# Layer 1 on tiles of 128 tokens as the stationary side, weights moving, adapters of four batches packed, act turned by VectorE and DRAM

## The chip, the cores and the metric

The kernel runs on one core of one Trainium2 chip. The metric is the device time of one execution in microseconds (us); lower is better. The engines are TensorE (PE; its weight loads are listed apart as PEld), VectorE (DVE), ScalarE (ACT), GpSimd (POOL) and SyncE (SP). SP, ACT and POOL also issue transfers; all of them run on the same 16 DMA engines.

## The reference, cut to what matters

The input x is 128 batches of 32 tokens with 512 features, float32. Layer 0 is a linear layer with a mixture of 8 low-rank experts, the best two per token; layer 1 is a gated MLP of hidden size 1376 whose three matrices each carry a rank-16 adapter, chosen per batch out of 16. Both add to x.

```python
# layer 0: language_ids = itok_B_0_7, one of 8 experts per batch gets a bias
base = einsum('btd,od->bto', x, W)
h = einsum('btd,erd->bter', x, A)
x = x + base + 2.0 * einsum('bter,bte,eor->bto', h, gates, B)

# layer 1: lora_indices = itok_B_2_6, one adapter per batch of 32 tokens
def lora_add(base, inp, A, B):
    t = einsum('bri,bni->bnr', A[0][lora_indices], inp)
    return base + einsum('bor,bnr->bno', B[0][lora_indices], t) * 0.5
gate = lora_add(einsum('bnh,fh->bnf', x, W_gate), x, A_gate, B_gate)
up   = lora_add(einsum('bnh,fh->bnf', x, W_up),   x, A_up,   B_up)
act  = silu(gate) * up
x = x + lora_add(einsum('bnf,hf->bnh', act, W_down), act, A_down, B_down)
```

Each product must keep more than one float32r factor gives, so every operand is split in two float32r parts, hi (a cast on ACT) and lo (x - hi on DVE), and a product is three matmuls: hi*hi, hi*lo, lo*hi.

## The kernel before

Features stand on the partitions and tokens on the free side (xT, outT). The 4096 tokens are cut into 8 chunks of 512 (`NCH`, `N`). Layer 0 runs over all chunks and leaves x1 in DRAM (`x1_scratch`), then layer 1 runs over all chunks. The order on each engine is written by hand and held together by counting semaphores.

Layer 0, one chunk: PE sums the router logits, h, and the base product; DVE computes the gates in a chain of small operations that ends in `gate_rows` (L508); PE turns the gates (L656) just before the last quarter of the base product; DVE multiplies them into h (`hg_sb`, L515), ACT and DVE split it (L339, L433), and PE adds the expert product. DVE is idle between `gate_rows` and `hg_sb`.

Layer 1, one chunk: for each of 11 blocks f of 128 hidden units PE holds weights stationary and moves 512 tokens. `base_gu` makes gate and up (12 matmuls each, L611 to L613), `lora_gu` adds the adapter part, `down` makes the block's share of the output. An adapter holds for 32 tokens only, so the adapters of 8 batches stand side by side in 128 rows and each half of a chunk (256 tokens, 8 batches) is a matmul of its own; the low-rank result is masked with `own`, so that each batch meets its own 16 rows. Weights (`w1_sb`, kept in SBUF as float32) and adapters are split again for every chunk (`his` L306, `los` L437). The adapters of a chunk are gathered from DRAM by SP.

```python
def down(c, f):
    w = (dn0, dn1)[(f + 1) % 2]
    for h in range(2):
        at = D + h * P
        mm = product(aux[:, half(h)], both(w, slice(at, at + P)), both((h1_hi, h1_lo), f % 2, half(h)), ...)
    for m in range(KD):
        mm = product(acc[:, m], both(w, slice(m * P, (m + 1) * P)), both((h1_hi, h1_lo), f % 2), f == 0, False)
```

## Time and profile before

| | |
|---|---|
| time, median of 3 runs | 1152.07 us (1151.83 to 1153.06) |
| the profiled execution: span | 1150.2 us |
| around its span, to the median | 1.9 us |
| PE busy | 1140.2 us, 99%, 6032 matmuls |
| DVE busy | 548.8 us, 48% |
| ACT busy | 409.7 us, 36% |
| granted TensorE clock | 1.00 throughout |
| DMA | 100.13 MB, 87 GB/s |
| layer 1 starts on PE at | 165.69 us |

The profiled execution has no time of its own beside its span; the three timed runs have a median of 1152.07 us, and 1.9 us of it lie outside the span. A busy PE is not a PE at its peak: matmul records overlap, so the pace is read from the distance between starts, not from a duration.

### The profile page before, as it was taken

Reading aid. Unit: us, or ns where it says so; the run is one execution under the profiler, and the core shown is the slowest. Engines: PE = TensorE matmul, PEld = TensorE weight load, DVE = VectorE, ACT = ScalarE, POOL = GpSimd, SP = SyncE. Lnnn points to the kernel's source line nnn. Section 1 sums busy time; section 2 is a strip of 40 time slices with the busy share of each in tenths; the row PEclk is TensorE's granted clock in tenths of the full one; section 3 lists DMA queues with packets and bytes.
Section 4 is the critical chain, followed back from the end, with each engine's and each line's share of the span. In section 5 each row is a group of like instructions: output and inputs, shape, how many; then the busy total and the mean of one; then the engine's idle time right before and its main releaser. Section 6 shows DMA issues by size and latency. Waiting matters only on the chain.

```text
span 1150.2 us, 18703 instructions
## 1 busy us (share of the span) xinstructions
PE 1140.2 (99%) x6032; PEld 979.7 (85%) x6032; DVE 548.8 (48%) x865; ACT 409.7 (36%) x681; POOL 20.2 (2%) x39
## 2 busy tenths in 40 slices
PE   8999999999999999999999999999999999999998
PEld 6787888888888898889888888888888988888887
DVE  5545465345543464445444453456334643454443
ACT  3121235334333343333433343343333433334331
POOL 3000000000000000000000000000000000000000
PEclk9999999999999999999999999999999999999999
DMA  9744333023402232113311340234021321132000
GB/s 351 255 159 152 113 108 103 19 65 87 145 22 65 57 98 87 50 53 105 101 41 45 93 137 18 64 84 144 25 59 52 97 93 53 50 94 82 19 1 37
DMA packets 77138, 100.13 MB, mean 87 GB/s; under 512 B 15634, under 2 KB 48403, under 8 KB 76947
## 3 DMA queue, kind: packets, MB, share of 16 engines
q1 hardware_dynamic: 71410, 75.07, 22.4%
q0 software_dynamic: 5664, 24.38, 5.4%
q8 instruction: 20, 0.33, 0.1%
q14 instruction: 44, 0.35, 0.1%
HBM read 82.61 MB, written 16.78 MB: 86 GB/s over the span
## 4 chain that ended last, share of the span: by engine, by line
PE 99%; DMA 0%; DVE 0%; SPq 0%; ACT 0%; issue 0%
PE rot L611 20%; PE rot L612 20%; PE rot L613 20%; PE acc L611 11%; PE acc L612 11%; PE acc L613 11%; PE aux L613 2%; PE aux L612 2%; PE aux L611 2%; PE rot L625 1%; PE rot L626 1%; DMA x_in<-xT 0%; PE rot L656 0%; DVE x_lo L433 0%; PE aux L645 0%; SPq L191 0%
## 5 line engine op out<-in xcount | busy, mean ns | idle before, releaser
L611 PE MATMUL rot<-x_hi,gu_hi 128*128 128x512 f32 (+1 forms) x800 | 302.4, 378 | 1.2 <-DVE dn_lo L437 1.2
L612 PE MATMUL rot<-x_lo,gu_hi 128*128 128x512 f32 (+1 forms) x800 | 302.2, 378 | 0.0
L613 PE MATMUL rot<-x_hi,gu_lo 128*128 128x512 f32 (+1 forms) x800 | 301.0, 376 | 0.0
L564 DVE TENSOR_TENSOR silu<-silu,rot 128x512 f32<-128x512 f32 x88 | 60.6, 688 | 365.4 <-PE rot L613 365.4
L613 PEld LDWEIGHTS rot<-x_hi,gu_lo 128*128 128x128 f32 x800 | 150.6, 188 | 28.3
L611 PEld LDWEIGHTS rot<-x_hi,gu_hi 128*128 128x128 f32 x800 | 150.9, 189 | 26.8 <-issue 1.6
L612 PEld LDWEIGHTS rot<-x_lo,gu_hi 128*128 128x128 f32 x800 | 151.0, 189 | 24.1
L393 ACT CAST h_hi<-silu 128x512 fp32r<-128x512 f32 x88 | 54.5, 620 | 292.3 <-DVE silu L564 292.3
L611 PE MATMUL acc<-h_hi,dn_hi 128*128 128x512 f32 x352 | 138.1, 392 | 0.0
L612 PE MATMUL acc<-h_lo,dn_hi 128*128 128x512 f32 x352 | 138.0, 392 | 0.0
L437 DVE TENSOR_TENSOR gu_lo<-w_sb,gu_hi 128x1024 fp32r<-128x1024 f32 x88 | 107.8, 1225 | 61.1 <-ACT gu_hi L306 61.1
L613 PE MATMUL acc<-h_hi,dn_lo 128*128 128x512 f32 x352 | 136.9, 389 | 0.0
L385 ACT ACTIVATE silu<-rot 128x512 f32<-128x512 f32 x88 | 52.5, 597 | 223.9 <-PE rot L613 223.9
L613 PE MATMUL rot<-t_hi,gu_lo 128*128 128x256 f32 x352 | 99.6, 283 | 0.0
L612 PE MATMUL rot<-t_lo,gu_hi 128*128 128x256 f32 x352 | 99.5, 283 | 0.0
L611 PE MATMUL rot<-t_hi,gu_hi 128*128 128x256 f32 x352 | 98.7, 280 | 0.0
L433 DVE TENSOR_TENSOR h_lo<-silu,h_hi 128x512 fp32r<-128x512 f32 x96 | 66.5, 693 | 66.3 <-ACT h_hi L393 60.8
L306 ACT CAST gu_hi<-w_sb 128x1024 fp32r<-128x1024 f32 x88 | 92.0, 1046 | 3.5 <-DVE y_out L529 3.5
L613 PEld LDWEIGHTS acc<-h_hi,dn_lo 128*128 128x128 f32 x352 | 66.1, 188 | 14.5
L611 PEld LDWEIGHTS acc<-h_hi,dn_hi 128*128 128x128 f32 x352 | 66.5, 189 | 11.5
L612 PEld LDWEIGHTS acc<-h_lo,dn_hi 128*128 128x128 f32 x352 | 66.4, 189 | 10.4
L611 PEld LDWEIGHTS rot<-t_hi,gu_hi 128*128 128x128 f32 x352 | 66.9, 190 | 6.5
(118 smaller groups left out, 1518.4 us busy)
## 6 DMA issues: line engine op xcount, KB each, us to landing
bgu_sb<-bgu SPq DMA_DIRECT2D x384, 48.0 KB, 1.9
adn_sb<-adn SPq DMA_DIRECT2D x128, 88.0 KB, 2.0
w_sb<-w POOLq DMA_DIRECT2D x11, 768.0 KB, 12.7
agu_sb<-agu SPq DMA_DIRECT2D x128, 64.0 KB, 1.8
x_scratch<-y_out POOLq DMA_DIRECT2D x8, 1024.0 KB, 8.5
x_in<-x_scratch SPq DMA_DIRECT2D x8, 1024.0 KB, 8.1
y_out<-x_scratch SPq DMA_DIRECT2D x8, 1024.0 KB, 5.4
x_in<-xT SPq DMA_DIRECT2D x7, 1024.0 KB, 6.1
```

Of the source, the lines that this page charges most:

```text
L306: ins = nc.scalar.copy(hi, src)
L385: nc.scalar.activation(silu[:, f % 2], rot[:, (2 * f + 2) % 3, :], ACT.Silu).then_inc(silu_done, 1)
L393: nc.scalar.copy(h1_hi[:, f % 2], silu[:, f % 2]).then_inc(h1_hi_done, 1)
L433: nc.vector.tensor_tensor(out, x, hi.bitcast(F32), ALU.subtract).then_inc(done, 1)
L437: ins = nc.vector.tensor_tensor(low, src, hi.bitcast(F32), ALU.subtract)
L564: nc.vector.tensor_tensor(s, s, rot[:, (2 * f + 3) % 3, :], ALU.mult).then_inc(h1_done, 1)
L611: nc.tensor.matmul(out, wh, xh, start=first, stop=False, skip_group_check=True)
L612: nc.tensor.matmul(out, wh, xl, start=False, stop=False, skip_group_check=True)
L613: return nc.tensor.matmul(out, wl, xh, start=False, stop=last, skip_group_check=True)
L625: nc.tensor.matmul(rot[:, 1, :], wr_both[:, k], x_hi[:, k], start=(k == 0), stop=False)
L626: mm = nc.tensor.matmul(rot[:, 1, :], wr_both[:, k], x_lo[:, k], start=False, stop=(k == KD - 1))
```

## The change

Layer 0 keeps its products. Layer 1 is written anew, over 32 tiles of 128 tokens (`NT`). In `wide` and `down` the tokens' activations are the stationary 128x128 side and the weights move, in blocks of hidden units `FN` = 384, 512 and 480 columns (`FO`). The hi and lo parts of gate and up weights (`wg_hi`, `wg_lo`) and of down (`wd`) are made once and stay in SBUF. The splitting of gate/up weights and of all adapters is done in 25 pieces (`PIECES`) during layer 0, four per chunk (`PER_CHUNK`), through two staging buffers (`stage`, filled by POOL). Pieces of gate/up weights stay in SBUF; the split adapters go to DRAM (`store_piece`, on SP), since each tile gathers its own. A tile has four batches. Four adapters with hi and lo fill the 128 rows of `b_sb` (4 x 2 x 16), so one matmul with `st` (hi or lo of the low-rank result, masked and turned by DVE in `turn_t`, held twice over hi and lo rows) serves all of them. The down adapters are 64 more columns beside the 512 of W_down (`DW` = 576, moved as two halves of 288, `DH`); `gather_adn` writes them into `wd`, 16 columns at a time. The tokens come out of `wide` on the partitions, while `down` contracts over hidden units, so act has to be turned: DVE turns blocks of 32x32 (`hidden`), ACT stores the tile to DRAM and loads it back in another order (`store_and_turn`), and ACT and DVE split it. x1 is turned the same way for the residual. Work is laid out in slots: slot i does `wide` of tile i and `down` of tile i-2; slots 0 and 1 have no `down`, slots 32 and 33 nothing else.

```diff
+NT = TOK // P
+FO, FN = (0, 384, 896), (384, 512, 480)
+DW = D + BPT * R1
+DH = DW // 2
+PER_CHUNK = 4
@@ SP
+            def store_piece(n):
+                sp.wait_ge(split_lo_done, n + 1)
...
+                elif kind == "bdn":
+                    for e in range(E1):
...
+                        for low in range(2):
+                            sp.dma_start(bd_dram[at:at + R1], ...).then_inc(done, 16)
+                else:
+                    for e in range(8):
+                        for low in range(2):
+                            sp.dma_start(b_dram[fb][at:at + R1], ...).then_inc(done, 16)
+            def gather_adn(named):
+                for b, e in enumerate(named):
+                    sp.dma_start(wd[:, :, D + R1 * b:D + R1 * b + R1].bitcast(F32),
+                                 adn_dram[bass.ds(e, 1)].rearrange("e p (f r) -> (e p) f r", r=R1)).then_inc(adn_landed, 16)
@@ ACT
+            def split_hi(n):
+                act.wait_ge(stage_landed[n % 2], 16 * (n // 2) + 16)
+                after(act, parts_stored[n % 2], 16 * stored_before(n))
...
+            def store_and_turn(i):
+                act.wait_ge(y_turned, NB * i + NB)
+                act.dma_start(act_dram, y[:].rearrange("p q f b -> p (q f b)")).then_inc(y_stored, 16)
+                act.wait_ge(y_stored, 16 * i + 16)
+                after(act, z_lo_done, i)
+                turned = act_dram.rearrange("(g a) (q c) -> q a g c", g=BPT, q=4)
+                for q in range(4):
+                    act.dma_start(z[SEQ * q:SEQ * q + SEQ].rearrange("a g f b -> a g (f b)"), turned[q]).then_inc(z_landed, 16)
+            def slot(i, s, at):
+                if at >= 1 and has(at, -1):
+                    store_and_turn(i - 1)
+                if has(at, 1):
+                    tile_hi(i + 1, 1 - s)
+                if has(at, 0):
+                    silu(i, s, 0)
...
+                if at >= 1 and has(at, -1):
+                    split_act(i - 1)
@@ DVE, layer 0, between gate_rows and hg_sb
+                for n in pieces_of(c):
+                    split_lo(n)
@@ DVE, layer 1
+            def slot(i, s, at):
+                if has(at, 0):
+                    turn_t(i)
+                if has(at, 1):
+                    tile_lo(i + 1, 1 - s)
+                if at >= 2:
+                    turn_td(i - 2, banks)
+                if has(at, 0):
+                    hidden(i, s, 0)
...
@@ PE
+            def wide(i, s, fb, g, summed):
+                for k in range(KD):
+                    product(bank, (xs[s][0][:, k], xs[s][1][:, k]), (wg_hi[:, k, cols], wg_lo[:, k, cols]), k == 0, False)
+                if fb == 0 and g == 0:
+                    pe.wait_ge(t_lo_done, i + 1)
+                if g == 0:
+                    pe.wait_ge(b_landed[fb], 64 * i + 64)
+                nc.tensor.matmul(bank, st[:, 0, g], b_sb[:, cols], start=False, stop=False, skip_group_check=True)
+                nc.tensor.matmul(bank, st[:, 1, g], b_sb[:, cols], start=False, stop=True, ...).then_inc(summed, 1)
+            def down(i, banks):
+                pe.wait_ge(adn_landed, 64 * i + 64)
+                pe.wait_ge(z_lo_done, i + 1)
+                for f in range(NF):
+                    for part, w in ((z_hi, 2 * f), (z_hi, 2 * f + 1), (z_lo, 2 * f)):
+                        for h in range(2):
+                            mm = nc.tensor.matmul(banks[h], part[:, f], wd[:, w, h * DH:(h + 1) * DH], ...)
```

**PE, layer 1.** Before, at the end of a block f of layer 1: the adapter part in halves of 256 tokens (t is the masked low-rank result), then the down adapter part into `aux` and the down product.

```order
L611 MATMUL rot<-t_hi,gu_hi 128x256
L612 MATMUL rot<-t_lo,gu_hi 128x256
L613 MATMUL rot<-t_hi,gu_lo 128x256
L611 MATMUL aux<-h_hi,dn_hi 128x256
L612 MATMUL aux<-h_lo,dn_hi 128x256
L613 MATMUL aux<-h_hi,dn_lo 128x256
L611 MATMUL acc<-h_hi,dn_hi 128x512
```

After, from the end of the low-rank product of a tile (`xs` are the two parts of x1) over the start of `down` into `wide`, whose adapter part is two matmuls per bank:

```order
L800 MATMUL rot<-a_sb,xs_hi 128x256
L800 MATMUL rot<-a_sb,xs_lo 128x256
...
L825 MATMUL acc<-wd,z_hi 128x288 x4
L825 MATMUL acc<-wd,z_lo 128x288 x2
...
L735 MATMUL rot<-wg_hi,xs_hi 128x384
L736 MATMUL rot<-wg_lo,xs_hi 128x384
L737 MATMUL rot<-wg_hi,xs_lo 128x384
...
L815 MATMUL rot<-b_sb,st 128x384
L816 MATMUL rot<-b_sb,st 128x384
```

The moving side went from tokens (512 or 256) to weights (288 to 512), and the adapter part from three matmuls per half to two over the whole block.

**ACT, layer 1.** Before, the steady part of a chunk: per block a silu, the split of act, and the splits of weights and adapters.

```order
L385 ACTIVATE silu<-rot 128x512
L393 CAST h_hi<-silu 128x512
L306 CAST gu_hi<-w_sb 128x1024
L306 CAST gu_hi<-bgu_sb 128x512
L306 CAST dn_hi<-w_sb 128x512
L306 CAST dn_hi<-adn_sb 128x256
```

After, one slot (y is act turned in blocks by DVE, z what comes back from DRAM):

```order
L485 DMA act_scratch<-y 128x1408
L490 DMA z<-act_scratch 32x4x352 x4
L454 CAST xs_hi<-xt_in 128x512
L481 ACTIVATE s_sb<-rot 128x384
L496 CAST z_hi<-z 128x4x11x32
L481 ACTIVATE s_sb<-aux 128x512
L481 ACTIVATE s_sb<-rot 128x480
```

Weight splits have left layer 1; two transfers, of which the second waits for the first, stand ahead of the slot's other ACT work.

**SP, layer 0.** Before, SP issued one load of x per chunk and some gathers there. After, from the load of chunk 5 on (`parts` are the split adapters):

```order
L223 DMA adn_scratch<-parts 128x4x352 x2
L230 DMA bd_scratch<-parts 16x512 x32
L235 DMA b_scratch<-parts 16x768 x16
L211 DMA x_in<-xT 128x4x512
L235 DMA b_scratch<-parts 16x1024 x16
L235 DMA b_scratch<-parts 16x960 x16
L235 DMA b_scratch<-parts 16x768 x16
L235 DMA b_scratch<-parts 16x1024 x16
```

The 112 small stores here (L230, L235), and 16 more behind them, are new on this queue.

## Rows read from the trace of the kernel before

**Rows 1.** The page's busy times: us, share of the span, instructions.

```profile
PE 1140.2 (99%) x6032; PEld 979.7 (85%) x6032; DVE 548.8 (48%) x865; ACT 409.7 (36%) x681; POOL 20.2 (2%) x39
```

**Rows 2.** The page's chain that ended last, by engine.

```profile
PE 99%; DMA 0%; DVE 0%; SPq 0%; ACT 0%; issue 0%
```

**Rows 3.** Windows: a chunk of layer 0, layer 1, a chunk of it.

```profile
52.40:71.90 19.50, 19.50 (x89) 15.63 (x88) 10.01 (x26) 4.20 (x8) 0.75 (x1) 1.00 0.44 149
167.60:1148.00 980.40, 979.36 (x5314) 851.43 (x5313) 459.03 (x659) 367.12 (x603) 6.03 (x8) 1.00 0.23 69
420.00:542.60 122.60, 122.60 (x667) 106.65 (x667) 57.85 (x84) 46.22 (x76) 0.74 (x2) 1.00 0.25 74
```

**Rows 4.** Timeline of PE in layer 1: start us, us, instruction; 12 matmuls between neighbours.

```profile
335.66 0.40 PE L611 MATMUL rot<-x_hi,gu_hi 128*128 128x512 f32 x1
...
338.41 0.28 PE L611 MATMUL rot<-t_hi,gu_hi 128*128 128x256 f32 x1
...
339.84 0.40 PE L611 MATMUL acc<-h_hi,dn_hi 128*128 128x512 f32 x1
```

**Rows 5.** Timeline of DVE, ACT and PE in a chunk of layer 0.

```profile
55.49 0.43 DVE L508 TENSOR_SCALAR gate_rows<-ex 128x512 f32<-128x512 f32 x1
61.41 0.69 DVE L515 TENSOR_TENSOR hg_sb<-h_sb,rot 128x512 f32<-128x512 f32 x1 [5.48 <-PE rot L656]
62.78 0.69 DVE L433 TENSOR_TENSOR hg_lo<-hg_sb,hg_hi 128x512 fp32r<-128x512 f32 x1 [0.69 <-ACT hg_hi L339]
...
62.13 0.62 ACT L339 CAST hg_hi<-hg_sb 128x512 fp32r<-128x512 f32 x1 [8.54 <-DVE hg_sb L515]
...
63.99 0.39 PE L611 MATMUL acc<-hg_hi,b_hi 128*128 128x512 f32 x1
```

**Rows 6.** The page's groups: the splits of 1024 columns, count, busy us, mean ns.

```profile
L437 DVE TENSOR_TENSOR gu_lo<-w_sb,gu_hi 128x1024 fp32r<-128x1024 f32 x88 | 107.8, 1225 | 61.1 <-ACT gu_hi L306 61.1
L306 ACT CAST gu_hi<-w_sb 128x1024 fp32r<-128x1024 f32 x88 | 92.0, 1046 | 3.5 <-DVE y_out L529 3.5
```

**Rows 7.** DMA issues: count, KB each, median us from issue to landing.

```profile
w_sb<-w POOLq DMA_DIRECT2D x11, 768.0 KB, 12.7
x_scratch<-y_out POOLq DMA_DIRECT2D x8, 1024.0 KB, 8.5
outT<-y_out POOLq DMA_DIRECT2D x7, 1024.0 KB, 4.6
outT<-y_out SPq DMA_DIRECT2D x4, 256.0 KB, 2.1
```

**Rows 8.** SP's timeline: fixed and register-addressed transfers, merged with their count.

```profile
1.83 1.37 SPq L191 DMA_DIRECT2D x_in<-xT  x3
...
352.65 8.96 SPq L174 DMA_DIRECT2D agu_sb<-agu  x16
```

**Rows 9.** DVE's timeline, small operations of the gate chain.

```profile
52.24 0.19 DVE L480 TENSOR_REDUCE top<-logit 128x4 f32<-128x32 f32 x1
52.35 0.41 DVE L484 TENSOR_TENSOR above<-logit 128x256 f32<-128x256 f32 x1
```

**Rows 10.** The page's DMA queues (packets, MB, share), and the window of 16 gathers of agu.

```profile
q1 hardware_dynamic: 71410, 75.07, 22.4%
q0 software_dynamic: 5664, 24.38, 5.4%
...
352.60:361.60 9.00, 9.00 (x50) 7.79 (x49) 3.56 (x6) 2.29 (x5) 0.00 (x0) 1.00 0.37 103
```

**Rows 11.** Timelines at the start of layer 1 and at the end.

```profile
165.69 0.36 PE L611 MATMUL rot<-x_hi,gu_hi 128*128 128x256 f32 x1 [1.17 <-DVE dn_lo L437]
...
174.78 1.28 ACT L385 ACT_TABLE_LOAD   x1
...
1146.68 0.28 PE L613 MATMUL acc<-h_hi,bd_lo 128*128 128x256 f32 x1
...
1145.62 2.42 SPq L246 DMA_DIRECT2D outT<-y_out  x4
```

More of the change, by code:

```diff
@@ new lines, in build, with pieces_of, slots, has @@
+        block = ctx.enter_context(nc.Block())
+        def pieces_of(c):
+            return range(min(PER_CHUNK * c, NP), min(PER_CHUNK * (c + 1), NP))
+        def slots(eng, slot):
+            for i in range(4):
+                slot(i, i % 2, i)
+            with eng.Fori(2, NT // 2 - 1) as j:
+                slot(2 * j, 0, 4)
+                slot(2 * j + 1, 1, 4)
+            for i in range(NT - 2, NT + 2):
+                slot(i, i % 2, i)
+        def has(at, d):
+            return 0 <= at + d < NT
@@ L200, in _ @@
             sp.dma_start(b0_sb[:], b0).then_inc(b0_landed, 16)
[L201 removed]
+            load_x(1)
             sp.dma_start(adapter_sb[:], adapter).then_inc(adapter_landed, 16)
[L203 to L211 removed]
@@ L249, in _ @@
+            slots(sp, slot)
         @block.gpsimd
@@ L423, in _, with silu @@
-            layer1_chunk(0)
-            with act.Fori(1, NCH - 1) as c:
-                layer1_chunk(c)
-            layer1_chunk(NCH - 1, last=True)
+            act.wait_ge(xt_landed, 16)
+            nc.scalar.copy(xs[0][0][:], xt_in[:]).then_inc(xs_hi_done, 1)
+            def silu(i, s, fb):
+                n, par = NB * i + fb, (s + fb) % 2
+                act.wait_ge(gate_summed, n + 1)
+                after(act, y_turned, n - 1)
+                nc.scalar.activation(s_sb[par][:, 0:FN[fb]], gate_ps[par][:, 0:FN[fb]], ACT.Silu).then_inc(silu_done, 1)
@@ L428, in _ @@
+            slots(act, slot)
         @block.vector
@@ L606, in _ @@
+            slots(dve, slot)
         @block.tensor
@@ L630, in _ @@
             router(0)
-            def layer0_chunk(i, j, last=False):
-                c = 2 * i + j
-                first = isinstance(c, int) and c == 0
-                if first:
+            for c in range(NCH):
+                if c == 0:
                     pe.wait_ge(w0_lo_done, 2)
@@ L760, in _, with low_rank @@
-            layer1_chunk(0)
-            with pe.Fori(1, NCH - 1) as c:
-                layer1_chunk(c)
-            layer1_chunk(NCH - 1, last=True)
+            pe.wait_ge(split_lo_done, N_WGU)
+            def low_rank(i, s):
+                pe.wait_ge(a_landed, 64 * i + 64)
+                pe.wait_ge(xs_lo_done, i + 1)
+                after(pe, t_masked, i)
+                for k in range(KD):
+                    ranks = a_sb[:, :, 4 * R1 * k:4 * R1 * (k + 1)]
+                    for part in range(2):
+                        mm = nc.tensor.matmul(t_ps, xs[s][part][:, k], ranks, start=(k == 0 and part == 0),
+                                              stop=(k == KD - 1 and part == 1), skip_group_check=True)
+                mm.then_inc(t_summed, 1)
@@ new lines, in slot @@
+            def slot(i, s, at):
+                banks = last_ps if at == NT + 1 else down_ps
+                if has(at, 0):
+                    low_rank(i, s)
+                if at >= 2:
+                    if at == 2:
+                        pe.wait_ge(wd_lo_done, 6)
+                    if at < NT + 1:
+                        after(pe, out_added, 2 * (i - 2))
+                    down(i - 2, banks)
+                if has(at, 0):
+                    for fb in range(NB):
+                        after(pe, silu_done, NB * i + fb - 1)
+                        wide(i, s, fb, 0, gate_summed)
+                        if at == 0 and fb == 1:
+                            pe.wait_ge(x1_ready, KD * NCH)
+                        after(pe, h1_done, NB * i + fb - 1)
+                        wide(i, s, fb, 1, up_summed)
+                        if fb == 0 and at >= 2:
+                            low_rank_out(i - 2, banks)
+                else:
+                    low_rank_out(i - 2, banks)
@@ L766 @@
+            slots(pe, slot)
 def kernel(x, itok_B_0_7, itok_B_2_6, L0_cond_W, L0_cond_Wr, L0_cond_A, L0_cond_B, L1_cond_W_gate, L1_cond_W_up,
```

808 lines of the change are left out of this document (401 added, 407 removed).

## The prediction

> **What bounds the kernel now.** I read the busy times first: PE is busy 99% of the span, DVE 48%, ACT 36% [rows 1]. A busy share alone says little, so the chain that ended last is next: 99% of it is PE [rows 2]. Then windows of one chunk each: a chunk of layer 1 takes 122.6 us with PE busy throughout at a granted clock of 1.00 (2.4 GHz), a chunk of layer 0 19.5 us likewise; DMA engines are busy 25% and 44% [rows 3]. So only PE's work counts, as long as nothing else comes to the front. Its price is in the distance between starts: 12 matmuls of 512 columns take 2.75 us (229 ns each), 12 of 256 take 1.43 us (119 ns each) [rows 4]. From these two: 9 ns per matmul and 0.43 ns per column. Check: a chunk has 396 of the one and 270 of the other by the code, 90.8 + 32.2 = 123 us, against 122.6.
>
> **PE's work in layer 1 after the change**, per tile, by that line (288 columns 133 ns, 384 174, 480 215, 512 229, 224 106):
> - `wide`: 14 matmuls for each of gate and up in each block, 2 x 14 x (174 + 229 + 215) = 17.3 us
> - `down`: 66 of 288 columns, 8.8 us
> - low-rank in: 8 of 256, 0.95 us; low-rank out: 2 x 133 + 2 x 106 = 0.5 us
>
> That is 27.5 us for 128 tokens, where before it was 122.6 / 4 = 30.65. The 32 tiles hold 880 us of PE work against 981: 101 us less. Most of it comes from the adapters: before, 270 narrow matmuls a chunk; now two more per bank in `wide`, 64 of the 576 columns in `down` and twelve narrow ones. No row shows a 288-column matmul; if 256 were already held up by its weight load and the true line were flat below, 288 could not cost under 119 or over 229; I take the line.
>
> By the Trainium skill (TensorE: Matmul & The Clock Gate, section Back-to-back issue gap) a warm matmul takes N/2.4 + 2.5 ns, 216 ns at 512. The row shows 229, so the measurement decides; by the rule a tile would be 60,608 columns / 2.4 + 162 x 2.5 ns = 25.7 us and layer 1 some 58 us shorter than in my sum.
>
> **What the change adds in layer 0.** Between `gate_rows` and `hg_sb` DVE is idle 5.48 us, since it waits for PE to turn the gates. `gate_rows` starts at 55.49, so its end is G = 55.9; `hg_lo` ends at 63.47 and PE begins the expert product at 63.99, G + 8.1 [rows 5]. In that gap now stand four splits. One costs 1.05 us on ACT and 1.23 on DVE [rows 6]. The first two are staged ahead: DVE is done with them at G + 2.4. The load for the third waits for the first's lo (G + 1.2). Landing times of POOL's transfers lie between 4.6 us for 1 MB and 12.7 for 768 KB behind ten others [rows 7]; for 512 KB in a calmer queue I take 4.7. It lands at G + 5.9, hi ends 7.0, lo 8.3, the fourth's 9.5. Then `hg_sb`, `hg_hi`, `hg_lo` as in rows 5, 2.1 us: G + 11.6. PE waits 3.5 us in chunks 1 and 2, about 5 in chunk 0, where staging starts late, about 5 in chunk 3, whose pieces wait for a 1 MB store as well, and 3.5 in chunk 4.
>
> Chunk 5 is worse. SP issues fixed transfers at 0.47 us each (3 in 1.37 us) [rows 8]. Piece 18 is stored in 32 of them, 15 us, and pieces 19 to 24 in 16 each, 7.5 us. Piece n is split into the buffer that piece n - 2 must have left. Count from the store of 18, which starts at G4 + 8.3: 18 is out at G4 + 25, 19 at 33, 20 at 40, 21 at 48. So in chunk 5 piece 20 is split by 27, 21 by 35, 22 by 42 and 23 by 50, and `hg_lo` ends at 52. PE needed it at G4 + 19.5 + 3.5 + 8.1 = 31: it waits 21 us. Chunk 6 has one piece, staged long since: nothing. Sum 5 + 3.5 + 3.5 + 5 + 3.5 + 21 = 41.5 us. Ends: if loads and stores cost nothing beyond their issue, the four splits fit the gap in chunks 0 to 4, and chunk 5 still waits some 17 us; with landings of 8.5 us [rows 7] each of the first five is 4 longer and chunk 5 some 6, near 67.
>
> **The start of layer 1.** Before, it starts at 165.69 [rows 11], after a wait of 1.17; the last product of layer 0 ends near 164.5. Now: 164.5 + 41.5 = 206. In slot 0 PE waits 3 us for `turn_t`, which stands behind four adds to `y_out`. ACT's first silu stands behind `tile_hi(1)`, whose data need the last x1 store and a load (209 + 7 + 3.5, then 0.6), and a table load of 1.28 us [rows 11]: 222. Then come six splits of W_down through two staging buffers, three rounds of load, hi and lo (about 7 us each, the first load hidden): silu of block 1 at 238. PE would be there at 229: 9 us. `turn_t(1)` stands behind two more blocks on DVE: 3.5 us. Slots 0 and 1 hold 37.4 us of PE work and end at 259.
>
> **The steady slots** (2 to 31), from the start of a slot: low-rank ends at 0.95, `down` at 9.8, gate and up of block 0 at 12.2 and 14.6, block 1 at 21, block 2 at 27.5. What must be ready, and when:
> - `turn_t`: DVE needs block 2's product and turn (to 1.7), then ten operations of 0.2 to 0.4 us [rows 9]: 4.3, wanted at 12.2.
> - `td` (the down adapter) is wanted by PE at 14.6, and stands on DVE behind `tile_lo`, which waits for ACT's `tile_hi`, which stands behind `y`'s store and its landing. Store from 2.1; 704 KB, at landings of 2.1 us for 256 KB and 4.6 for 1 MB [rows 7], with gathers beside it: 5.5, so 7.6. Four loads at 0.45: 9.4. `tile_hi`, `tile_lo`, turn of x: 11.4. No row shows a turn on DVE; between 0.2 us and twice a 128x512 operation (0.69 us, rows 5), I take the 0.69. `turn_td`, ten small operations [rows 9]: 13.1. Slack 1.5 us. Nothing on PE.
> - z lands about 15 and is wanted a slot later.
> - `gather_adn` is issued when `down` ends, 9.8, and wanted at 28.4: 18.6 us. It is 4 transfers of 128 x 22 runs of 64 bytes: 11,264 packets, 704 per DMA engine. The nearest row: 16 gathers of agu (2048 packets of 512 bytes) keep the engines busy 0.37 x 16 x 9.0 = 53 us, 26 ns a packet; the software queue has 0.054 x 16 x 1150.2 = 994 us for 5664 packets of 4304 bytes, 175 ns [rows 10]. The line through both gives 8 ns for 64 bytes. Bounds: 3 ns (by bytes alone) and 26 (as dear as 512 bytes). I take 10, a little over the line: 7 us. It lands in time.
> - SP issues 24 transfers per slot at 0.56 us [rows 8], 13.5 us. DVE's and ACT's work is under 14 us.
> - DMA: 4.6 MB besides, some 14 us per engine by the same line, and 7: 21 of 27.5.
>
> 30 slots x 27.5 = 825: 1084.
>
> **The end.** Nothing covers the last tile's turn: store to 7, loads to 12, hi 1.5, lo 1.9, `down` 8.8, `turn_td` 1.8, the last product 0.5, adds 0.9 and a store that lands 2 to 2.4 us after (as at the end before, rows 11): 30 us. Span 206 + 53 + 825 + 30 = 1114; with the 1.9 us outside it, 1116.
>
> **The rivals.**
> - *The gather of the down adapters is late* (slower). It decides from the packet's price p: 704 p, plus 5.4 us of others' packets on the engines and 2 us of latency, passes 18.6 us at p = 16 ns; the kernel is slower than before once a slot loses 1.2 us (36 / 30), at p = 17.6. At 26 ns a slot is 7 us longer: 1116 + 212 = 1328. For it: no row has such short runs, and the three bounds straddle 16. Against: the line gives 8. Chance 0.22. The Trainium skill speaks for it (DMA: Bandwidth & Descriptors, section Specifications): line rate wants 512 bytes or more, and below that the engine reads, modifies and writes. No row here has a 64-byte run to test it.
> - *The turn through DRAM is late.* `y`'s store landing at 8.5 us, as x_scratch does [rows 7], instead of 5.5, puts `td` at 16.1: 1.5 us per slot, 1161. It speaks for this that ACT stands still for a landing. Chance 0.13.
> - *Layer 0 hides the splits* (issue cheaper, loads quicker): 1116 - 25 = 1091. Chance 0.12.
> - *PE's matmuls do not follow the line*, for lack of a row at 288: at 120 ns for 288, 28 us less; at 150, 36 more. Chance 0.05.
>
> **How the numbers follow.** My forecast, PE bound in layer 1 with stalls in layer 0 and at the edges, has 0.48; its own range is 1095 to 1140. Faster than 1149.8 (0.2% is about what a measurement of this kernel can tell): 0.48 + 0.12 + 0.03 of the last + 0.02 of the second = 0.65. Within 0.2%: 0.04. Slower: 0.31. Slower is 0.21 of the first rival, 0.09 of the second and 0.01 of the last. The range leaves out the far half of the first rival, where a packet costs 21 ns or more, and goes below the third: 1075 to 1220.
>
> **What the profile would show.** Starts 133 ns apart in `down` and 229 in the 512 block. A wait of PE for `hg_lo` of 3 to 5 us in the first chunks and near 20 in the sixth, with SP issuing to `b_scratch` all through it. Layer 1 from about 206. Slots of 27.5 us with PE at 99%. If instead PE waits at the start of `down` with `wd<-adn_scratch` as releaser and DMA busy over 80%, the first rival holds; if it waits before the low-rank product out (L833), on `turn_td`, the second does. I would be wrong altogether if PE sat idle in `wide` for `b_sb`, or if the clock fell in the waits.

## The result: 1154.92 us against 1152.29, where 1116 was forecast

The changed kernel takes 1154.92 us (median of 11 runs, 1153.47 to 1157.61), the kernel before 1152.29 beside it (11 runs, 1151.71 to 1153.93). The ratio is 1.002, 95% interval 1.0011 to 1.0029. The profiled execution of the changed kernel spans 1155.2 us, against 1114 by my sum: 41 us to find.

First the page and the chain of the changed kernel, the answers to [rows 1, 2] (the page's columns are us, share of the span, instructions):

```profile
PE 1063.3 (92%) x5888; PEld 957.9 (83%) x5888; DVE 497.5 (43%) x1128; ACT 182.3 (16%) x264; POOL 153.2 (13%) x273
...
PE 82%; DMA 5%; SPq 5%; DVE 4%; issue 2%; ACT 1%; POOL 0%; DVEq 0%; ACTq 0%
```

PE's busy time fell by 77 us, but PE is no longer the whole chain: it has 82% of it, and DMA, SP and DVE have 5, 5 and 4%. The windows say in which stretches (busy us of each engine, then granted clock, DMA share, GB/s; [rows 3] are those of before):

```profile
20.00:214.74 194.74, 149.43 (x630) 118.43 (x629) 96.64 (x193) 49.27 (x79) 18.50 (x31) 0.87 0.66 194
220.00:279.50 59.50, 41.36 (x188) 35.50 (x187) 23.28 (x40) 12.45 (x16) 6.97 (x12) 0.86 0.75 191
279.53:307.24 27.71, 27.71 (x164) 25.63 (x164) 11.83 (x28) 3.55 (x5) 4.06 (x7) 1.00 0.89 191
583.30:611.01 27.71, 27.71 (x164) 25.63 (x163) 11.88 (x28) 3.55 (x5) 4.10 (x7) 1.00 1.00 201
1110.70:1155.20 44.50, 21.81 (x141) 20.99 (x139) 8.06 (x24) 1.37 (x1) 3.31 (x6) 0.75 0.47 73
```

The first is layer 0 from 20 us to where the last `hg_sb` stands. The third and fourth are one slot each, a tile of 128 tokens: 27.71 us, PE busy for all of it at a clock of 1.00 (2.4 GHz). The second is slots 0 and 1, the last the end; in both PE sits idle for long and its clock is below 1. The same stretch of layer 0 before, up to its last `hg_sb`, with the same matmuls but one:

```profile
20.00:159.05 139.05, 139.05 (x629) 111.62 (x629) 72.04 (x169) 30.76 (x57) 5.33 (x7) 1.00 0.53 182
```

What PE waited for (us in total, times, longest):

```profile
PE acc L735 <- DVE hg_lo L527: 45.3, 6, 22.4
PE aux L735 <- ACT s_sb L481: 10.7, 1, 10.7
PE acc L825 <- DMA wd<-adn_scratch: 8.6, 1, 8.6
```

The three largest waits are one for each stretch: six times in layer 0, once in slot 1, once at the end. The steady slots hold none.

**Layer 0.** DVE's `gate_rows` to `hg_sb` took 5.9 us in each chunk before [rows 5] (2.9 in chunk 0). Now, from the starts of the two in DVE's timeline, 9.9, 9.0, 8.6, 13.1, 11.5, 28.8, 5.8, 5.8. The spans are 48.4 us longer in sum, and the last `hg_sb` starts 55.7 us later than before (214.74 for 159.05). The two windows split these 55.7 us. PE is idle for 194.74 - 149.43 = 45.3 us, which are the six waits above. For the same matmuls it is busy 149.43 us instead of 139.05, and its clock there is 0.87 instead of 1.00: the other 10.4 us are the clock, which is at half for a while after each such wait. A part of them falls inside the spans, so the spans overstate the waits. Chunk 5 as SP and ACT show it:

```profile
128.15 17.32 SPq L230 DMA_DIRECT2D bd_scratch<-parts  x32
145.51 7.63 SPq L235 DMA_DIRECT2D b_scratch<-parts  x16
153.18 0.43 SPq L211 DMA_DIRECT2D x_in<-xT  x1
153.65 31.79 SPq L235 DMA_DIRECT2D b_scratch<-parts  x64
```

```profile
147.02 1.05 ACT L447 CAST parts<-stage 128x1024 fp32r<-128x1024 f32 x1 [3.48 <-DMA bd_scratch<-parts]
154.65 0.99 ACT L447 CAST parts<-stage 128x960 fp32r<-128x960 f32 x1 [6.58 <-DMA b_scratch<-parts]
164.65 0.83 ACT L447 CAST parts<-stage 128x768 fp32r<-128x768 f32 x1 [9.01 <-DMA b_scratch<-parts]
172.00 1.04 ACT L447 CAST parts<-stage 128x1024 fp32r<-128x1024 f32 x1 [6.52 <-DMA b_scratch<-parts]
```

SP issues row store after row store from 128 on, and each of ACT's four splits of chunk 5 waits for the stores of the piece two before it, in the buffer that it will write.

**The start of layer 1.** ACT's second silu stands behind the six splits of W_down, SP's second pair of W_down loads behind a gather of down adapters:

```profile
228.16 8.93 SPq L252 DMA_DIRECT2D wd<-adn_scratch  x4
...
242.75 8.49 SPq L303 DMA_DIRECT2D wd_stage<-wdn  x4
```

```profile
247.31 1.04 ACT L513 CAST wd<-wd_stage 128x1024 fp32r<-128x1024 f32 x1 [9.35 <-DMA wd_stage<-wdn]
...
255.94 0.59 ACT L481 ACTIVATE s_sb<-aux 128x512 f32<-128x512 f32 x1
```

Four transfers with 2816 runs of 64 bytes each hold SP for 8.93 us, over 2 us each, where [rows 8] gave 0.56. The silu that I put at 238 came at 255.94. Of these 18 us 14 are layer 0's: layer 1 starts at 220.0 instead of 206, so the silu comes 36 us behind that start instead of 32.

**The end.** The gather of the last tile's down adapters can only be issued when the `down` before it has ended, 9 us behind the last wide matmul:

```profile
1119.68 6.45 SPq L252 DMA_DIRECT2D wd<-adn_scratch  x4
```

```profile
1130.99 0.61 PE L825 MATMUL acc<-wd,z_hi 128*128 128x288 f32 x1 [8.59 <-DMA wd<-adn_scratch]
1131.39 0.44 PE L825 MATMUL rot<-wd,z_hi 128*128 128x288 f32 x1
...
1136.81 0.29 PE L825 MATMUL acc<-wd,z_hi 128*128 128x288 f32 x1
1136.94 0.29 PE L825 MATMUL rot<-wd,z_hi 128*128 128x288 f32 x1
```

The activations (`z_lo`) were ready at 1124.7, the adapters landed at 1130.9. PE was idle 8.6 us, then its matmuls started 0.24 us apart (1.2 GHz) until 1136.7 and 0.13 from there (2.4 GHz).

### The profile page after: what moved, and what is told of

Its sections match the earlier page's. It is cut to its first block, busy times and chain, and to the rows that moved or that the text cites. A ratio compares the mean times of both kernels' runs of the same rounds, so it can differ in the third digit from the quotient of the medians.

```text
span 1155.2 us, 18840 instructions
## 1 busy us (share of the span) xinstructions
PE 1063.3 (92%) x5888; PEld 957.9 (83%) x5888; DVE 497.5 (43%) x1128; ACT 182.3 (16%) x264; POOL 153.2 (13%) x273
## 4 chain that ended last, share of the span: by engine, by line
PE 82%; DMA 5%; SPq 5%; DVE 4%; issue 2%; ACT 1%; POOL 0%; DVEq 0%; ACTq 0%
PE acc L825 24%; PE rot L735 7%; PE rot L736 7%; PE rot L737 7%; PE acc L735 5%; PE acc L736 5%; PE acc L737 5%; PE aux L735 3%; PE aux L737 3%; PE aux L736 3%; PE rot L800 2%; SPq L235 2%; PE rot L815 2%; PE rot L816 2%; SPq L230 1%
## 5 line engine op out<-in xcount | busy, mean ns | idle before, releaser
L825 PE MATMUL acc<-wd,z_hi 128*128 128x288 f32 x1386 | 244.7, 297 | 8.6 <-DMA wd<-adn_scratch 8.6
L825 PEld LDWEIGHTS acc<-wd,z_hi 128*128 128x128 f32 x1386 | 205.6, 190 | 8.9 <-DMA wd<-adn_scratch 8.8
L825 PE MATMUL acc<-wd,z_lo 128*128 128x288 f32 x693 | 149.7, 296 | 0.0
L735 PE MATMUL rot<-wg_hi,xs_hi 128*128 128x384 f32 (+2 forms) x384 | 142.6, 371 | 2.3 <-ACT s_sb L481 2.3
L736 PE MATMUL rot<-wg_lo,xs_hi 128*128 128x384 f32 (+2 forms) x384 | 141.9, 370 | 0.0
L737 PE MATMUL rot<-wg_hi,xs_lo 128*128 128x384 f32 (+2 forms) x384 | 141.8, 369 | 0.0
L825 PEld LDWEIGHTS acc<-wd,z_lo 128*128 128x128 f32 x693 | 112.7, 190 | 0.0
L735 PE MATMUL aux<-wg_hi,xs_hi 128*128 128x512 f32 (+2 forms) x192 | 72.1, 375 | 10.7 <-ACT s_sb L481 10.7
L735 PEld LDWEIGHTS rot<-wg_hi,xs_hi 128*128 128x128 f32 x384 | 72.0, 188 | 11.7 <-ACT s_sb L481 2.7
L736 PEld LDWEIGHTS rot<-wg_lo,xs_hi 128*128 128x128 f32 x384 | 72.1, 188 | 8.9
L527 DVE TENSOR_TENSOR xs_lo<-xt_in,xs_hi 128x512 fp32r<-128x512 f32 x32 | 22.2, 692 | 128.9 <-ACT xs_hi L454 128.9
```

The lines of the kernel that those rows point to most:

```text
L527: nc.vector.tensor_tensor(out, x, hi.bitcast(F32), ALU.subtract).then_inc(done, 1)
L735: nc.tensor.matmul(out, wh, xh, start=first, stop=False, skip_group_check=True)
L736: nc.tensor.matmul(out, wh, xl, start=False, stop=False, skip_group_check=True)
L737: return nc.tensor.matmul(out, wl, xh, start=False, stop=last, skip_group_check=True)
L825: mm = nc.tensor.matmul(banks[h], part[:, f], wd[:, w, h * DH:(h + 1) * DH], start=(f == 0 and part is z_hi and w == 0), stop=False, skip_ ...
```

## The experiments

Fifteen kernels follow, each with its median, its ratio to the kernel before on the same chip, and the 95% interval of the ratio. The theory after the trace: the steady slots are as forecast, and the loss stands in the three stretches. For layer 0 the numbers to compare are the eight spans from `gate_rows` to `hg_sb`, and the start of the last `hg_sb`, from DVE's timelines; then how long PE is idle from 20 us to that point, and how much longer than before it is busy there. That last column is the clock but for 1 to 2 us.

| kernel | chunks 0 to 7, us | last `hg_sb` | PE idle | PE busy, more | median |
|---|---|---|---|---|---|
| before | 2.9, then 5.9 | 159.05 | 0 | 0 | 1152.29 |
| changed | 9.9, 9.0, 8.6, 13.1, 11.5, 28.8, 5.8, 5.8 | 214.74 | 45.3 | 10.4 | 1154.92 |
| spread | 12.0, 15.8, 10.6, 10.6, 10.3, 11.0, 5.8, 5.8 | 208.34 | 32.7 | 16.6 | 1145.76 |
| two late | 4.0, 4.9, 4.7, 5.6, 4.3, 24.2, 6.7, 5.7 | 194.60 | 27.5 | 8.1 | 1134.99 |
| both | 4.6, 16.7, 10.7, 12.8, 11.1, 10.4, 4.9, 5.8 | 213.34 | 39.3 | 15.0 | 1150.10 |
| both, no wait | 4.5, 4.4, 5.3, 4.9, 4.5, 5.6, 5.3, 5.8 | 213.78 | 41.1 | 13.7 | 1152.41 |
| and x load first | 4.8, 4.9, 7.3, 5.2, 4.5, 4.7, 4.9, 5.8 | 165.00 | 3.1 | 2.9 | 1106.19 |
| few stores | 10.1, 9.0, 8.4, 13.1, 11.9, 21.5, 5.8, 5.8 | 207.35 | 38.5 | 9.8 | 1148.31 |

### Spread: adapter pieces between the others

```diff
+PIECES = [p for c in range(6) for p in (_A[c], _W[2 * c], _W[2 * c + 1], _B[c])] + [_B[6]]
```

> The 25 pieces in another order: each chunk of layer 0 splits one piece of down or input adapters, two of gate/up weights and one of those that are stored in 16 or 32 small transfers. Theory (SP's small stores hold up the sixth chunk): the extra wait of that chunk, 22.9 us between gate_rows and hg_sb beyond the usual, falls to about 3, and the fourth and fifth from 7.1 and 5.6 to about 3; with the half clock after the waits, 28 us less than the changed kernel, 1127 us. Rival (the waits come from the loads through the two staging buffers): every chunk has as many loads as before, so under 8 us are gained and the total stays above 1147.

1145.76 us (ratio 0.9936, 0.9917 to 0.9955). Beyond the usual span, chunk 5 fell from 22.9 to 5.1 us as it should, but chunk 1 (behind the 32 stores of the down B) rose from 3.1 to 9.9, chunk 0 from 7.0 to 9.1, and chunks 2 to 4 stand near 4.6: each chunk still has four splits in the gap. PE is idle 12.6 us less, but the clock costs 6 us more, as more of the chunks now hold a long wait. 1127 was not reached.

### Two of the four splits behind the chunk's own work

```diff
-                for n in pieces_of(c):
+                for n in pieces_of(c)[:2]:
                     split_hi(n)
...
+                for n in pieces_of(c)[2:]:
+                    split_hi(n)
             act.wait_ge(xt_landed, 16)
```

(and the same for `split_lo`, behind the adds to `y_out`)

> Of a chunk's four pieces the last two are split after y_out, the first two where they were. Theory (the third and fourth piece wait for their load, which begins only when the first's lo is done): the extra waits of chunks 1 to 5 (7.0, 3.1, 2.7, 7.1, 5.6 us) vanish and that of chunk 6 stays near 20; 1155 to 1127. Rival (four splits are too much work for DVE in any place): the work moves to where the gate chain starts, each chunk stays 3 us longer, and the total is above 1145.

1134.99 us (0.9841, 0.9825 to 0.9858). The spans of chunks 0 to 4 lose nothing any more; that of chunk 5 still has 24.2 us. Two splits fit the gap, four don't: shown. The spans do not hold all of the loss, though. The last two `hg_sb` come 26.4 and 27.1 us behind the ones before them, instead of 19.5. Most of the first surplus is the tail of the long wait and the half clock behind it (to 149.3); in the second PE waits 4.1 us for `hg_lo` of chunk 6 and 3.9 us for the parts of the next x, whose load SP issues behind all the row stores:

```profile
137.75 33.58 SPq L235 DMA_DIRECT2D b_scratch<-parts  x64
171.37 0.42 SPq L211 DMA_DIRECT2D x_in<-xT  x1
```

This is the wait that the next kernels run into.

### Both

> Both edits together. Theory: no chunk of layer 0 waits beyond the usual, the clock stays at 1.00 there, and layer 1 starts on PE near 166 us instead of 220; with an unchanged rest, 1155 - 54 = 1101 us. Rival (the two edits mend the same wait): the sum is no better than the better of the two, 1125 or so.

1150.1 us (0.9974, 0.9965 to 0.9984): worse than either alone, so my picture of layer 0 lacked something. ACT's timeline of this kernel shows what:

```profile
53.99 0.78 ACT L440 CAST wg_hi<-stage 128x704 fp32r<-128x704 f32 x1 [14.28 <-DMA bd_scratch<-parts]
...
80.13 1.04 ACT L440 CAST wg_hi<-stage 128x1024 fp32r<-128x1024 f32 x1 [8.48 <-DMA b_scratch<-parts]
```

A W_gate/W_up piece writes `wg_hi`, never `parts`, yet it waits until `parts` has been stored. While all these pieces stood first that cost nothing; behind a B piece it costs the 16 or 32 row stores.

### Both, without that wait

```diff
-                after(act, parts_stored[n % 2], 16 * stored_before(n))
+                if kind != "wgu":
+                    after(act, parts_stored[n % 2], 16 * stored_before(n))
```

> The kernel with adapter pieces spread over the chunks and two of four splits late (1150.1 us), and one wait less: a W_gate/W_up piece, which writes nothing into the buffers of the parts, no longer waits until the parts of the adapter pieces before it are stored. Its trace had that wait once in each chunk (14.3, 8.5 and 11.0 us on ScalarE in chunks 1 to 3), because SyncE issues the 16 row stores of a B piece in 7.5 to 10.8 us and the 32 of the down B in 17.3. Theory (the splits are held by stores that SyncE issues one by one, and this false wait is what made the spread order no better): chunks go from 27 to about 21 us, the last hg_sb comes at about 170 instead of 213, and the run takes 1105 to 1120 us. Rival (SyncE itself is the limit: the x load and the next adapter piece stand behind the same stores, so the wait only moves): chunks stay at 25 or more and the run above 1135.

1152.41 us (0.9987, 0.9975 to 1.0). The rival was right: all spans in the table are back at 4 to 6 us, and nothing is won, since PE is idle as long as before, in another place. PE's and ACT's waits name it:

```profile
PE rot L756 <- DVE x_lo L532: 41.6, 7, 10.8
```

```profile
ACT x_hi L473 <- DMA x_in<-xT: 57.9, 6, 13.6
```

and SP's timeline why, since SP comes to the x load only behind the stores:

```profile
35.53 17.09 SPq L232 DMA_DIRECT2D bd_scratch<-parts  x32
52.67 0.42 SPq L213 DMA_DIRECT2D x_in<-xT  x1
...
67.36 10.82 SPq L237 DMA_DIRECT2D b_scratch<-parts  x16
78.23 0.42 SPq L213 DMA_DIRECT2D x_in<-xT  x1
```

### And the x load first

```diff
-                for n in pieces_of(c - 2):
+                for n in pieces_of(c - 2)[:2]:
                     store_piece(n)
                 sp.wait_ge(x1_ready, KD * (c - 1))
                 load_x(c)
+                for n in pieces_of(c - 2)[2:]:
+                    store_piece(n)
```

> The kernel of spread order, two late splits and no wait of the W_gate/W_up pieces (1152.4 us), with SyncE issuing the x load of a chunk ahead of the stores of the last two pieces of the chunk before, instead of behind them. In that trace the wait had moved to the x load (13.6, 9.4 and 9.5 us on ScalarE in chunks 1 to 3), issued behind 7.6 to 17 us of row stores. Theory (SyncE's order was the last thing that held the chunks): chunks take 20 to 22 us instead of 28, the last hg_sb comes at 165 to 180 instead of 213.8, and the run takes 1105 to 1120 us. Rival (the 128 row stores are too many for SyncE wherever they stand, and the next adapter piece waits for them): chunks of 25 us or more, the run above 1130.

1106.19 us (0.9592, 0.9579 to 0.9604), the last `hg_sb` at 165.00. Moving one issued transfer per chunk ahead of the row stores is worth 46 us, on top of the three edits before it; what it is worth without them was not tried. SP now:

```profile
32.75 0.38 SPq L213 DMA_DIRECT2D x_in<-xT  x1
35.72 17.19 SPq L232 DMA_DIRECT2D bd_scratch<-parts  x32
...
53.43 0.58 SPq L213 DMA_DIRECT2D x_in<-xT  x1
56.11 10.79 SPq L237 DMA_DIRECT2D b_scratch<-parts  x16
```

All 128 row stores are still issued, as slowly; nobody waits for them. So layer 0 can hold all the splits and stores of the change for 6 us (165.00 for 159.05), not 55.

### Few stores instead of many

```diff
-                    for e in range(8):
-                        for low in range(2):
-                            at = 2 * R1 * (8 * h + e) + R1 * low
-                            sp.dma_start(b_dram[fb][at:at + R1], src[R1 * e:R1 * e + R1, ...
+                    for low in range(2):
+                        at = 1024 * low
+                        sp.dma_start(b_dram[fb].rearrange("(e two r) c -> two e r c", two=2, r=R1)[low, 8 * h:8 * h + 8],
+                                     src[:, at:at + 2 * FN[fb]].bitcast(F32)).then_inc(done, 16)
```

> The changed kernel with one thing other: a B piece is stored by 2 transfers of 128 rows instead of 16 of 16 rows, the down B by 4 instead of 32 (the same bytes to the same addresses, 16 transfers issued instead of 128). Theory (in chunks 4 and 5 of layer 0 the splits waited 5.6 and 22.9 us because SyncE issues the row stores one by one at about 0.5 us): those two waits shrink to about 3 us each, as in chunks 1 and 2, and with the clock that stays up the run takes 1126 to 1133 us. Rival (it is the bytes on the way, or the landing, and not the issuing): chunk 5 still waits over 12 us and the run is above 1143.

1148.31 us (0.9964, 0.9951 to 0.9976). The rival was nearer: chunk 5 still waits 15.6 us. So the number of issued transfers was not the whole price. SP's timeline and the window of that wait:

```profile
146.85 21.28 SPq L234 DMA_DIRECT2D b_scratch<-parts  x8
```

```profile
146.00:168.00 22.00, 7.76 (x37) 6.06 (x35) 4.67 (x5) 2.39 (x3) 1.61 (x3) 0.74 0.59 192
```

Eight transfers held SP for 21.3 us, 2.7 us each, with the DMA engines busy 59%. The Trainium skill (DMA: Bandwidth & Descriptors, section Why a DMA increments its semaphore by 16 and not by 1) says that a transfer runs on the largest number of engines, 16 at most, that divides the slowest dimension of both its patterns: here 8 of the source's 128 rows and the target's 8 adapters, so 8 engines. The share of 0.59, in which POOL's transfers are counted too, does not speak against that. That it is the cause is not shown: no run had a target pattern that 16 divides.

### The down adapters of tile 0 gathered behind W_down

```diff
-            gather_adn(named)
...
                         sp.dma_start(wd_stage[q % 2][:, 0:n], ...
+                    gather_adn(adapters(0))
```

> Only the first gather of down adapters is moved: behind the loads of W_down for splitting, instead of ahead of four of them. Theory (64-byte runs fill the queue, so that SP stood 8.9 us at four transfers, and the loads behind came late): slot 2 starts 4 to 9 us earlier, total 1148 to 1151. Rival (the loads wait for the splits of the staging buffers, not for the queue): no change beyond 1 us.

1161.39 us (1.0075, 1.0057 to 1.0093): slower by 6, where a gain was expected. W_down's loads came 3.4 us sooner and the second silu at 251.06, but the gather now stood ahead of tile 1's B rows:

```profile
PE aux L815 <- DMA b_sb<-b_scratch: 11.5, 1, 11.5
```

The same gather, 6.9 us of SP here, was moved in front of something more urgent. (Its layer 0 ended 2.1 us later than the changed kernel's, which the edit does not touch; so the edit itself costs some 3.4 of the 5.5 us between the two spans.)

### Another start of layer 1

W_down comes through four buffers (they lie where `z` and its halves will), its splits stand between the silus of tile 0, the gather stands in slot 1, and tile 1 is loaded before the last chunk's store.

```diff
+                if at == 1:
+                    gather_adn(adapters(0))
...
+                if at == 0:
+                    wd_his(range(0, 2))
                 if has(at, 0):
                     silu(i, s, 1)
+                if at == 0:
+                    wd_his(range(2, 6))
```

> The changed kernel with another start of layer 1 only: W_down is loaded through four buffers instead of two, its twelve splits stand between the silus of tile 0 instead of ahead of the second silu, the down adapters of tile 0 are gathered after those of tile 2's A instead of ahead of the second W_down loads, and tile 1 is loaded before the last chunk's store. Theory (the 6.5 us that tiles 0 and 1 took over two steady slots are the second silu, held to 255.9 by the splits, and the half clock behind that wait): 59.5 us become 53 to 55, the run 1148 to 1151. Rival (the clock of the start was already down from layer 0's last wait, and the splits fill time in which TensorE had work): no more than 1.5 us, the run 1153 or more.

1143.15 us (0.9914, 0.99 to 0.9929), 11.8 us less than the changed kernel, twice what I expected. The 10.7 us wait for the silu is gone, the second silu stands at 234.77, and what is left at the start are waits of 1.0 and 3.6 us for `st`, 4.6 us in place of 18.1. Which of the four parts of the edit gave how much was not tried apart.

### The end: adapters a slot early

```diff
+                    if at == NT - 1:
+                        for b, e in enumerate(adapters(NT - 1)):
+                            sp.dma_start(adn_last[:, :, R1 * b:R1 * b + R1].bitcast(F32), ...
```

(in the last `down` the 576 columns are 288 of W_down, 224 of W_down and 64 of `adn_last`; the start flag of the 64 makes the first term of the last tile's 224 columns drop out of the sum, and the kernel leaves it out; the next one does not set that flag)

> The changed kernel, but the down adapters of the last tile are gathered one slot earlier into a buffer of their own, and the last down product is 288 + 224 + 64 columns (99 matmuls instead of 66). Theory (the gather could only be issued when the down product before it had ended, its 8.6 us of wait stood on the path, and TensorE's clock fell in it): the wait goes, the run is 1155 minus 8.6 minus about 2 of clock plus 1 to 2 for the 33 more matmuls, 1144 to 1148. Rival (something else arrives as late, the turned activations or the td chain, and the time is lost there): 1152 or more.

1160.97 us (1.007, 1.0057 to 1.0083), 6 slower. PE's wait went, from 8.6 to 3.4 us, and the product began 8.4 us sooner, at 1122.58. But:

```profile
1120.00:1130.00 10.00, 7.42 (x34) 7.46 (x34) 1.63 (x1) 0.77 (x1) 2.74 (x5) 0.50 0.26 79
1130.00:1140.00 10.00, 10.00 (x48) 10.00 (x46) 0.00 (x0) 0.00 (x0) 0.00 (x0) 0.50 0.01 2
```

PE is busy without a gap and the clock stays at 0.50 for all 99 matmuls, 22.2 us for what took 11.6.

### The end: adapters early and the pause filled

```diff
+                    for n in range(28):
+                        nc.tensor.matmul(acc[:, 3, :], wg_hi[:, 0, 0:P], wg_hi[:, 0, 0:N], start=(n == 0), stop=(n == 27), ...
```

> The changed kernel with the last tile's down adapters gathered a slot early into a buffer of their own (99 matmuls in the last down product, as before in the run that took 1161 us), and 28 matmuls of 512 columns whose result nobody reads, ahead of that product, while its activations are on their way. In the run without them the wait for the gather was gone and the product began 8.4 us sooner, but all 99 matmuls ran with a granted clock of 0.50 (22.2 us instead of 11.6). Theory (the clock fell in the pause of TensorE ahead of the product and that ate the gain): the 99 matmuls take 9 to 11 us, the last sum is reached 9 to 12 us sooner than in the changed kernel, the run takes 1142 to 1147 us. Rival (the small third matmul or the order of banks makes it slow, not the clock): no less than 1155.

1154.42 us (1.0015, 1.0005 to 1.0025), 6.5 under the run without fillers and equal to the changed kernel. The clock was the cause, as the 99 matmuls now take 11.9 us at 1.00 (the last filler is counted in the row):

```profile
1128.11:1139.96 11.85, 11.85 (x100) 11.73 (x98) 0.00 (x0) 0.00 (x0) 0.00 (x0) 1.00 0.01 1
```

But the 28 fillers ran 4.5 us beyond the moment `z_lo` was ready, and 99 matmuls take 3 us more than 66.

### The end: 66 matmuls, 12 fillers, two half stores

```diff
+                    nc.scalar.copy(wd[:, :, D:DW], adn_last[:].bitcast(F32)).then_inc(adn_copied, 1)
```

> The changed kernel with another end: the last tile's down adapters come a slot early into a buffer of their own and ScalarE copies them into their columns of W_down when the down product before has ended, so the last product keeps its 66 matmuls; 12 matmuls that nobody reads fill TensorE's pause; the last rows are stored by SyncE and ScalarE in two halves. Theory (the pause, then the clock, then the long store are the end's loss): the product begins about 6 us sooner (1124 to 1125 instead of 1131) and takes 9 instead of 11.6 us, and the store ends 2 to 4 us sooner: 1155 - 11 = 1144, 1141 to 1147. Rival (the fillers don't keep the clock, or the copy delays the activations' split): above 1149.

1147.07 us (0.9944, 0.9931 to 0.9958): 7.9 us won, 11 expected. PE's timeline:

```profile
1121.76 4.50 PE L841 MATMUL acc<-wg_hi 128*128 128x512 f32 x12
1126.10 0.29 PE L850 MATMUL acc<-wd,z_hi 128*128 128x288 f32 x1
```

From the sum before it the last product starts after 7.0 us instead of 11.5 and takes 9.0 instead of 11.6; the two half stores land in 1.8 us instead of 2.3. That makes 7.6 of the 7.9 us. The missing 3 us were the store, which I had thought to be the 8.7 us behind its issue (see the last section).

### The gathers of down adapters twice

```diff
+                    sp.dma_start(adn_more[:, :, R1 * b:R1 * b + R1],
+                                 adn_dram[bass.ds(e, 1)].rearrange("e p (f r) -> (e p) f r", r=R1)).then_inc(adn_landed, 16)
```

> The changed kernel, in which every gather of down adapters is made twice, the second time into a buffer that nothing reads, and the down product waits for both: 11,264 more runs of 64 bytes in each slot. Theory (the queues are close to full in the steady slots: the profile shows a DMA share of 0.89 to 1.00 there, and 64-byte runs cost about 11 to 13 ns of an engine each, 7.7 to 9.2 us for the 11,264 on 16 engines): the slots grow from 27.7 to 33 to 37 us and the run to 1320 to 1450. Rival (the share counts transfers in flight, with slack behind it): slots stay at 27.7 to 28.5 and the run below 1185.

1434.6 us (1.244, 1.2418 to 1.2461). `down` starts every 36.4 us and PE waits for these gathers:

```profile
PE acc L828 <- DMA adn_more<-adn_scratch: 189.9, 27, 18.1
```

The queue's rows, first of this kernel, then of the changed one (packets, MB, share of 16 engines):

```profile
q1 hardware_dynamic: 782194, 141.00, 74.4%
```

```profile
q1 hardware_dynamic: 419698, 117.93, 55.9%
```

0.744 x 16 x 1432.6 less 0.559 x 16 x 1155.2 is 6720 us more for 362,496 packets more: 18.5 ns for each. So the first rival of my prediction was a real mechanism, with room of 5.7 us per slot in the changed kernel. There SP issues the gather from 594.66 to 601.7, each of the four lands 6.2 to 7.2 us after its issue, the last at 607.1, and `down` wants it at 612.79:

```profile
594.66 7.07 SPq L252 DMA_DIRECT2D wd<-adn_scratch  x4
```

### Together

> All of it together: spread order, two splits late, no wait of the W_gate/W_up pieces, x load first, few stores, the other start of layer 1 and the end with early adapters and filled pause. Theory (the steady slots are as good as forecast, and what the change lost stands in layer 0, the start and the end, as sums that add up): layer 0 about 42 to 46 us shorter than in the changed kernel, the start 12, the end 10: 1155 - 66 = 1089, 1082 to 1100. Rival (the parts share the same waits, so that their gains don't add): above 1115.

1093.3 us (0.9483, 0.9464 to 0.9501), in the range. Its last `hg_sb` came at 171.82, 6.8 us behind the kernel with row stores. Hence two more with row stores, the first with the end as it is in the changed kernel, the second with the end of 66 matmuls:

> Layer 0 of the run of 1106.2 us (spread, two late, no wait of the W_gate/W_up pieces, x load first, all 128 row stores as in the changed kernel) with the start of layer 1 of the run of 1143.2 us. If the two gains add, as theory says, since they stand in different stretches: 1106 - 12 = 1094, 1091 to 1097. Rival (the start gained only what layer 0's late last store had cost): 1100 or more.

1091.41 us (0.947, 0.9457 to 0.9483).

> The kernel of the run before this one with the end of the first run of this call. Theory (three stretches, three gains): 1094 - 11 = 1083, 1079 to 1088, and by that the few stores cost the run with everything (1093.3) 5 to 10 us in layer 0, where its last hg_sb came 6.8 us later than with row stores. Rival (few stores are harmless): 1090 or more.

1084.27 us (0.9404, 0.9391 to 0.9416), 6% less than before. From the changed kernel: 48.7 (layer 0), 11.8 (start) and 7.9 (end) sum to 68.4; measured are 70.7. The gains add within 2 us. The few stores, which alone had helped by 6.6 us, cost time once SP's order is right: the last `hg_sb` stands at 171.82 with them, at 165.00 and 161.96 in the kernels with row stores. What PE still waits for at the edges:

```profile
PE rot L792 <- DVE wr_both L562: 5.5, 1, 5.5
PE aux L858 <- DVE st L562: 5.1, 1, 5.1
PE acc L882 <- DVE sd L562: 4.3, 2, 2.2
PE acc L778 <- DVE hg_lo L562: 3.3, 1, 3.3
```

## Why the prediction was wrong, step by step

- **The steady slots** (PE bound at 27.5 us, no wait): right. 27.71 us, 6 us over the 30. `down` takes 8.80 us in every slot, 133 ns for 288 columns as the line said. The Trainium skill's formula for a matmul by itself (TensorE: Matmul & The Clock Gate, section Back-to-back issue gap), N/2.4 + 2.5 ns, would make it 122.5 ns; the trace does not agree here either. The DMA share in these slots is 0.89 to 1.00, where I had 21 of 27.5 us (0.76); no wait came of it.
- **`td` with a slack of 1.5 us:** right. `y`'s store lands in 4.1 us, the turn of 128 x 512 on DVE takes 0.70 us, and PE never waits for it: the second rival did not come.
- **The gather of 64-byte runs lands in time:** right in its result, with 5.7 us to spare where I had 4.2. Its effect on SP was missed: I issued it at 0.56 us, one took 7.07 / 4 = 1.8 in a steady slot and 8.93 / 4 = 2.2 at the start.
- **Layer 0, five waits of 20.5 us in chunks 0 to 4, 21 in chunk 5:** PE's waits are 22.9 us in the five and 22.4 in chunk 5, 45.3 for 41.5. The mechanism was right, the term 4 us short.
- **The clock after a wait, which I costed at nothing:** the step that failed most. I named it among the things that would make me wrong and gave it no term. It cost 10.4 us in layer 0, 3.6 in slots 0 and 1 (PE is busy 41.4 us there, where the same matmuls take 2 x 27.71 - 2 x 8.80 = 37.8 in steady slots) and 2.8 in the last `down` (11.6 us for 8.8): 17 of the 41 us.
- **Slots 0 and 1 in 53 us:** failed, 59.5. 3.6 of the 6.5 us are the clock; PE's waits are 18.1 us in sum, where I had 3 + 9 + 3.5 = 15.5. I forgot the gather of tile 0 on SP ahead of W_down's third load; in the kernel that moved it the silu came 6.9 us sooner, counted from the start of layer 1.
- **The end in 30 us:** failed, 44.5. I counted `down(31)` behind the activations only. Its adapters wait for the end of `down(30)`, which itself stands behind the last wide block. So the last product starts 20.3 us after that block, where I had 15.4; then come 2.8 us of clock and, behind the landing of the last store, 6.3 us for which I had no term. A `DRAIN` of POOL fills them (see the last section).

6 + 14 + 6.5 + 14.5 = 41 us, all that was missing (layer 0's 14 is 4 of waits and 10 of clock).

The forecast's sign hung on this: 101 us of PE work less, of which I let layer 0 and the edges eat 65 (the span of 1150.2 less 1114 leaves 36), where they eat 106 (the span grew by 5). Neither rival that I feared took place. What I did not see is that the 42 us which I gave to layer 0 were no price of the splits, but of where splits and stores stood. Two splits in another place took 20 us away, and 46 of the 55 went with one transfer issued earlier, once two splits were late, the adapter pieces spread and a needless wait gone.

## What to carry to other kernels

Where work is moved into another stage, list for every in-order queue what stands behind each instruction, the long runs of small stores above all: an urgent load behind 16 of them costs more than the stores. When a removed wait brings nothing, read which wait took its place before giving the theory up; here four edits were worth 49 us together, of which one alone gave 20, another 9, and three of them together 2.5. And price the first and last trip of a pipeline by its own releases, with the clock that follows an idle stretch, since a gain of 2.9 us in each of 32 tiles is gone with 94 us elsewhere.

## What the hardware showed that I had not expected

- SP is held by a transfer of many short runs: a gather of 2816 runs of 64 bytes took 1.8 us to issue in the steady slot shown and 2.2 at the start, where the x load took 0.4.
- Three kernels ran the last product in three ways. In the changed one, behind 8.6 us of idle PE, it had 1.2 GHz for 5.7 us and 2.4 GHz from there. With the early adapters alone (99 matmuls of 288, 224 and 64 columns, behind 3.4 us of idle PE) it had 1.2 GHz for all of its 22 us, though PE was busy throughout (granted clock 0.50); why the clock did not come back there is open. With matmuls of 512 columns in the pause it had 2.4 GHz from its start. The Trainium skill (TensorE: Matmul & The Clock Gate, section Why this matters for your kernels) wants idle gaps between bursts of matmuls kept short, lest the clock fall; the three runs agree as to the fall.
- Behind the landing of the last store (1148.85) the changed kernel spans 6.3 us more, in which no engine is busy and no DMA engine moves anything; before it was 0.4. The trace's list of instructions, sequencers' included, has a `DRAIN` of POOL there, from 1149.03 for 5.95 us, and nothing else of length. In the kernel before POOL's `DRAIN` took 2.19 us and stood at 1037.1, where nobody waited for it; there SP waited for the last store, here POOL does. The fifteen kernels above have it too, 5.8 to 5.9 us long. Two half stores on other queues left it where it was, since POOL still waited for their landing (1140.6) before its `DRAIN`. What sets its length is open (POOL issues 257 transfers here, 26 before), and a kernel in which POOL ends before the last store lands was not tried.

```profile
1149.20:1150.20 1.00, 0.00 (x0) 0.00 (x0) 0.00 (x0) 0.00 (x0) 0.00 (x0) 0.50 0.00 0
...
1154.20:1155.20 1.00, 0.00 (x0) 0.00 (x0) 0.00 (x0) 0.00 (x0) 0.00 (x0) 0.50 0.00 0
```
